# Routed experts' first layer with the gathered rows stationary and the weights moving, and W1 and W3 gathered apart

### What is the reference?

```python
x = x + attention(layernorm(x))            # not touched by the change
xf = layernorm(x)
logits = xf @ gate_w.T
scores = sigmoid(logits)
_, topk_idx = top_k(logits + expert_bias, 2)
topk_w = take_along_axis(scores, topk_idx); topk_w /= topk_w.sum(-1) + 1e-10
gatew = (one_hot(topk_idx, 16) * topk_w[..., None]).sum(1)
for e in range(16):                        # routed experts, inner width 512
    h = silu(xf @ w1[e].T + b1[e]) * (xf @ w3[e].T + b3[e])
    y = y + gatew[:, e:e + 1] * (h @ w2[e].T + b2[e])
hs = silu(xf @ sw1.T + sb1) * (xf @ sw3.T + sb3)      # shared expert, inner width 1024
y = y + hs @ sw2.T + sb2
x = x + y
```

### What does the change do?

The first layer's operands change places: the turned rows (128x128) are stationary and the weights move 512 columns at a time, so a block has 8 matmuls for W1 and 8 for W3. Its result has the block's rows on the partitions, so the bias lies along the columns: it is added by one more matmul for each of W1 and W3, whose stationary operand is a column of a one-hot table spread over 128 columns and whose moving operand is `b13`, the biases of all experts as a sum of three bf16 parts on 80 partitions (built by VectorE during the shared expert's first layer, where 8 float32 matmuls and two copies go away). The product of the two halves is written as rows (`hrow`) and turned by 4 transposes, which a new copy on ScalarE evicts to `hT`. SiLU and the product are one instruction of 512 columns each instead of four of 128. The hidden banks are two pairs by turns, and the second layer's output has one pair of banks (`psC`, `psD`) instead of two. The cast table is split into `w1_bf` and `w3_bf`; W1 is gathered once W1 of three steps before has been read, W3 and `w13b` after W3, and TensorE waits for W1 ahead of the first half and for W3 and `w13b` ahead of the second.

```diff
-    w13_bf = nc.dram_tensor("w13_bf", [NE * 128, AHEAD], BF16, kind="Internal").ap()
+    w1_bf = nc.dram_tensor("w1_bf", [NE * 128, 4096], BF16, kind="Internal").ap()
+    w3_bf = nc.dram_tensor("w3_bf", [NE * 128, AHEAD - 4096], BF16, kind="Internal").ap()
...
-    bo1 = keepf[:, k0 + 128:k0 + 128 + 4 * NBLK]
-    bo3 = keepf[:, k0 + 320:k0 + 320 + 4 * NBLK]
-    onehot = keepf[0:16, k0 + 512:k0 + 512 + NBLK]
-    assert k0 + 560 <= 1280
+    b13 = keepf[:, k0 + 128:k0 + 640].bitcast(BF16)
+    assert k0 + 640 <= 1280
+    hot3 = wsm[:, 0:48]
+    BIAS_PARTS = (0, 32, 64)
+    NBIAS_ROWS = 80
...
-    bsil = [hbuf[:, 5120:5376].bitcast(F32), hbuf[:, 5376:5632].bitcast(F32), scr8[:, 0:128], scr8[:, 128:256]]
+    hrow = hbuf[:, 5120:5632]
+    bsil = scr8[:, 0:512]
...
+    psF_b = psF[:, :].bitcast(BF16)
...
     def hidden_bank(s, w):
-        return (psA, psB, psG)[(2 * s + w) % 3]
+        return ((psA, psB), (psG, psH))[s % 2][w]
...
         def cast_ahead(x):
-            for c0 in range(0, AHEAD, AHEAD // AHEAD_DMAS):
-                c1 = c0 + AHEAD // AHEAD_DMAS
-                e.dma_start(out=w13_bf[x * 128:(x + 1) * 128, c0:c1], in_=W["w13a"][x * 128:(x + 1) * 128, c0:c1]
+            rows = slice(x * 128, (x + 1) * 128)
+            for c0 in range(0, 4096, 2048):
+                e.dma_start(out=w1_bf[rows, c0:c0 + 2048], in_=W["w13a"][rows, c0:c0 + 2048]
+                            ).then_inc(landed("ahead"), 16)
+            for c0 in range(0, AHEAD - 4096, 1536):
+                e.dma_start(out=w3_bf[rows, c0:c0 + 1536], in_=W["w13a"][rows, 4096 + c0:5632 + c0]
                             ).then_inc(landed("ahead"), 16)
...
-        def gather_hidden(s):
+        def gather_w1(s):
             b, lane = block_of(s), s % LANES
-            e.indirect_dma_start(out=W13[lane][:, 0:AHEAD], out_offset=None, in_=w13_bf,
+            e.indirect_dma_start(out=W13[lane][:, 0:4096], out_offset=None, in_=w1_bf,
                                  in_offset=bass.IndirectOffsetOnAxis(ap=widx[:, b:b + 1], axis=0),
-                                 bounds_check=lim, oob_is_err=False).then_inc(landed(f"w13_{lane}"), 16)
+                                 bounds_check=lim, oob_is_err=False).then_inc(landed(f"w1_{lane}"), 16)
+
+        def gather_w3(s):
+            b, lane = block_of(s), s % LANES
+            e.indirect_dma_start(out=W13[lane][:, 4096:AHEAD], out_offset=None, in_=w3_bf,
+                                 in_offset=bass.IndirectOffsetOnAxis(ap=widx[:, b:b + 1], axis=0),
+                                 bounds_check=lim, oob_is_err=False).then_inc(landed(f"w3_{lane}"), 16)
             e.indirect_dma_start(out=W13[lane][:, AHEAD:8192], out_offset=None, in_=W["w13b"],
                                  in_offset=bass.IndirectOffsetOnAxis(ap=widx[:, b:b + 1], axis=0),
-                                 bounds_check=lim, oob_is_err=False).then_inc(landed(f"w13_{lane}"), 16)
+                                 bounds_check=lim, oob_is_err=False).then_inc(landed(f"w3_{lane}"), 16)
...
-        e.wait_ge(*pe.of("bsel"))
+        e.wait_ge(*dve.of("b13", 1))
...
         for s in range(NBLK):
+            if s + LANES < NBLK:
+                e.wait_ge(*pe.of("bh", s, 0))
+                gather_w1(s + LANES)
             if s + 5 < NBLK:
                 e.wait_ge(*pe.of("btr", s + 1))
                 gather_x(s + 5)
             if s + LANES < NBLK:
                 e.wait_ge(*pe.of("bh", s, 1))
-                gather_hidden(s + LANES)
+                gather_w3(s + LANES)
             if 1 <= s and s - 1 + LANES < NBLK:
                 e.wait_ge(*pe.of("by", s - 1))
...
-                    if j == 21:
-                        e.wait_ge(landed("b1nat"), 16)
-                        e.wait_ge(landed("b3nat"), 16)
-                        for fc_ in range(4):
-                            e.matmul(psC[:, fc_ * NBLK:(fc_ + 1) * NBLK], b1nat[:, fc_ * 128:(fc_ + 1) * 128], onehot,
-                                     start=True, stop=True)
-                        for fc_ in range(4):
-                            m = e.matmul(psC[:, 192 + fc_ * NBLK: 192 + (fc_ + 1) * NBLK],
-                                         b3nat[:, fc_ * 128:(fc_ + 1) * 128], onehot, start=True, stop=True)
-                        m.then_inc(*pe.tick("bsel"))
...
         def block_hidden(s, w):
             w13, bank = W13[s % LANES], hidden_bank(s, w)
             if w == 0:
-                e.wait_ge(landed(f"w13_{s % LANES}"), 32 * (s // LANES + 1))
+                e.wait_ge(landed(f"w1_{s % LANES}"), 16 * (s // LANES + 1))
                 e.wait_ge(*act.of("xtev", s))
                 if s >= 2:
-                    e.wait_ge(*dve.of("hm", s - 2, 3))
-            elif s >= 1:
-                e.wait_ge(*act.of("bsi", s - 1, 3))
-            for fc in range(4):
-                m = group(bank[:, fc * 128:(fc + 1) * 128],
-                          [(w13[:, w * 4096 + dc * 512 + fc * 128: w * 4096 + dc * 512 + (fc + 1) * 128],
-                            xT[s % 2][:, dc * 128:(dc + 1) * 128]) for dc in range(NDC)])
-            m.then_inc(*pe.tick("bh", s, w))
+                    e.wait_ge(*dve.of("hm", s - 2))
+            else:
+                e.wait_ge(landed(f"w3_{s % LANES}"), 32 * (s // LANES + 1))
+            b = block_of(s)
+            group(bank[:, :], [(hot3[0:NBIAS_ROWS, b:b + 1].broadcast_to([NBIAS_ROWS, 128]),
+                                b13[0:NBIAS_ROWS, w * 512:(w + 1) * 512])], final=False)
+            group(bank[:, :], [(xT[s % 2][:, dc * 128:(dc + 1) * 128],
+                                w13[:, w * 4096 + dc * 512: w * 4096 + (dc + 1) * 512]) for dc in range(NDC)],
+                  first=False).then_inc(*pe.tick("bh", s, w))
+
+        def hidden_transpose(s):
+            e.wait_ge(*dve.of("hm", s))
+            if s >= 1:
+                e.wait_ge(*act.of("hTev", s - 1))
+            transposes([psF_b[:, fc * 128:(fc + 1) * 128] for fc in range(4)],
+                       [hrow[:, fc * 128:(fc + 1) * 128] for fc in range(4)], idbf).then_inc(*pe.tick("htr", s))
         def block_out(s):
             w2 = W2[s % LANES]
-            pc, pd = ybanks(s)
             e.wait_ge(landed(f"w2_{s % LANES}"), 16 * (s // LANES + 1))
-            e.wait_ge(*dve.of("hm", s, 3))
-            if s >= 2:
-                e.wait_ge(*dve.of("yev", s - 2))
-            group2(pc[:, :], pd[:, :], [hT[s % 2][:, fc * 128:(fc + 1) * 128] for fc in range(4)],
+            e.wait_ge(*act.of("hTev", s))
+            if s >= 1:
+                e.wait_ge(*dve.of("yev", s - 1))
+            group2(psC[:, :], psD[:, :], [hT[s % 2][:, fc * 128:(fc + 1) * 128] for fc in range(4)],
                    [w2[:, fc * 1024: fc * 1024 + 512] for fc in range(4)],
                    [w2[:, fc * 1024 + 512:(fc + 1) * 1024] for fc in range(4)]
                    ).then_inc(*pe.tick("by", s))
...
         for s in range(NBLK + 1):
             if s < NBLK:
                 block_hidden(s, 0)
+            if s >= 1:
+                hidden_transpose(s - 1)
...
+        def ht_evict(s):
+            e.wait_ge(*pe.of("htr", s))
+            if s >= 2:
+                e.wait_ge(*pe.of("by", s - 2))
+            e.copy(hT[s % 2], psF_b[:, 0:512]).then_inc(*act.tick("hTev", s))
+
         xt_evict(0)
-        e.wait_ge(*dve.of("bo3"))
+        e.wait_ge(*dve.of("b13", 1))
         for s in range(NBLK):
-            b = block_of(s)
-            for fc in range(4):
-                e.wait_ge(*pe.of("bh", s, 0))
-                if s >= 1:
-                    e.wait_ge(*dve.of("hm", s - 1, fc))
-                e.activation(bsil[fc], hidden_bank(s, 0)[:, fc * 128:(fc + 1) * 128], AF.Silu,
-                             bias=bo1[:, fc * NBLK + b: fc * NBLK + b + 1]).then_inc(*act.tick("bsi", s, fc))
+            e.wait_ge(*pe.of("bh", s, 0))
+            if s >= 1:
+                e.wait_ge(*dve.of("hm", s - 1))
+            e.activation(bsil, hidden_bank(s, 0)[:, :], AF.Silu).then_inc(*act.tick("bsi", s))
+            if s >= 1:
+                ht_evict(s - 1)
             if s + 1 < NBLK:
                 xt_evict(s + 1)
             else:
                 gates_evict(0)
-        for b4 in range(1, 4):
-            gates_evict(b4)
+        gates_evict(1)
+        ht_evict(NBLK - 1)
+        gates_evict(2)
+        gates_evict(3)
...
-            e.tensor_scalar(onehot, excol[0:16, :], rc["p"][0:16, :], None, ALU.is_equal
-                            ).then_inc(*dve.tick("onehot"))
+            e.memset(hot3, 0.0).then_inc(*dve.tick("hot30"))
+            after_own()
+            for r in BIAS_PARTS:
+                e.tensor_scalar(hot3[r:r + 16, 0:NBLK], excol[r:r + 16, :], float(r), rc["p"][r:r + 16, :], ALU.add,
+                                ALU.is_equal).then_inc(*dve.tick("hot3", r))
...
-            if j == 22:
-                e.wait_ge(*pe.of("bsel"))
-                e.tensor_copy(bo1, psC[:, 0:4 * NBLK]).then_inc(*dve.tick("bo1"))
```

(55 more changed lines are left out.)

### What does the profiler show before the change?

One profiled execution on the slowest core, in us unless ns is written; L12 is line 12 of the kernel. 1 busy time (PEld: TensorE's weight loads), 2 busy tenths in 40 slices (PEclk: granted clock), 3 DMA queues, 4 the chain that ended last, 5 costly groups with the idle time before them and its releaser, 6 DMA issues.

```text
span 875.4 us, 16699 instructions; the slowest of 8 cores (836.8 to 875.4 us)
## 1 busy us (share of the span) xinstructions
PE 720.5 (82%) x6036; PEld 424.1 (48%) x6036; DVE 393.0 (45%) x762; ACT 247.9 (28%) x508; POOL 266.9 (30%) x304
## 2 busy tenths in 40 slices
PE   1467899999799999898887598659889879878983
PEld 1233333334445444444775476547667667653331
DVE  5865734437655476321232133213332333344877
ACT  2567413354442421112232122112222222220000
POOL 0570000000010300042454255435554555314540
PEclk9879999999999999999899899889999999999997
DMA  8999999999979999988669998992792797977997
GB/s 261 261 154 107 110 117 110 105 111 122 145 109 171 140 135 116 110 210 204 155 213 252 209 248 211 266 193 89 234 240 86 222 254 242 231 170 261 304 305 306
DMA packets 54127, 163.92 MB, mean 187 GB/s; under 512 B 19817, under 2 KB 19945, under 8 KB 49440
## 3 DMA queue, kind: packets, MB, share of 16 engines
q0 software_dynamic: 39136, 115.45, 73.4%
q1 hardware_dynamic: 10368, 33.25, 10.5%
q10 hardware_dynamic: 4544, 14.16, 4.4%
HBM read 328.50 MB, written 66.58 MB: 451 GB/s over the span
## 4 chain that ended last, share of the span: by engine, by line
PE 56%; DMA 20%; issue 9%; DVE 8%; POOL 3%; ACT 3%; another core or an unknown queue 0%; DVEq 0%; SPq 0%; ACTq 0%; POOLq 0%
PE psA L539 8%; PE psB L539 7%; DMA warena<-w,hbuf 6%; DMA fmA<-y_dr,hbuf 5%; PE psG L539 4%; DMA fmA<-w,hbuf 4%; DMA warena<-w13b,hbuf 3%; PE psC L551 3%; PE psH L539 3%; PE psD L539 3%; PE psD L552 3%; PE psE L558 3%; PE psF L689 2%; PE psF L551 2%; DMA biasf<-biases 2%
## 5 line engine op out<-in xcount | busy, mean ns | idle before, releaser
L539 PE MATMUL psB<-hbuf,warena 128*128 128x128 bf16 x992 | 64.9, 223 | 13.0 <-issue 7.9
L407 POOL DMA_DIRECT2D warena<-sw x2 | 1.1, 548 | 223.7 <-PE psE L558 223.7
L539 PEld LDWEIGHTS psB<-hbuf,warena 128*128 128x128 bf16 x992 | 59.5, 100 | 19.3 <-issue 17.0
L426 POOL DMA_INDIRECT stage<-ln_dr,hbuf x24 | 24.1, 1006 | 108.8 <-DVE hbuf L1435 58.7
L499 POOL DMA_INDIRECT fmA<-y_dr,hbuf x32 | 33.7, 1053 | 54.9 <-DVE xres L1473 22.5
L1045 ACT COPY hbuf<-psE 128x1024 bf16<-128x1024 bf16 x47 | 48.3, 1027 | 2.2 <-PE psE L558 1.8
L539 PE MATMUL psA<-hbuf,warena 128*128 128x128 bf16 x512 | 35.3, 234 | 13.7 <-DMA warena<-w13b,hbuf 12.2
L558 PE MATMUL psE<-idbf,stage 128*128 128x128 bf16 x304 | 27.1, 235 | 22.8 <-DVE stage L1124 20.9
L1458 DVE SCALAR_TENSOR_TENSOR hbuf<-psB,hbuf 128x128 bf16<-128x128 f32 x32 | 9.8, 347 | 78.2 <-PE psB L539 55.3
L432 POOL DMA_INDIRECT warena<-w_bf,hbuf x31 | 30.6, 988 | 44.6 <-PE psB L539 13.4
L539 PEld LDWEIGHTS psA<-hbuf,warena 128*128 128x128 bf16 x512 | 33.8, 106 | 18.6 <-issue 16.2
(11 more groups left out here) (386 smaller groups left out, 1763.8 us busy)
## 6 DMA issues: line engine op xcount, KB each, us to landing
w_bf<-w13a POOLq DMA_DIRECT2D x64, 448.0 KB, 77.8
y_dr<-hbuf SPq DMA_DIRECT2D x16, 512.0 KB
y_dr<-pPT SPq DMA_DIRECT2D x16, 512.0 KB
out<-xres ACTq DMA_DIRECT2D x16, 512.0 KB, 9.4
y_dr<-scr SPq DMA_DIRECT2D x15, 512.0 KB
warena<-sw POOLq DMA_DIRECT2D x3, 2048.0 KB, 16.9
xres<-x_in SPq DMA_DIRECT2D x4, 1024.0 KB, 25.3
xres<-x_in ACTq DMA_DIRECT2D x3, 1024.0 KB, 18.8
```

Of the source, the lines that this page charges most:

```text
L426: e.indirect_dma_start(out=xg[s % NX], out_offset=None, in_=ln2_dr, in_offset=bass.IndirectOffsetOnAxis(ap=gidx[:, b:b + 1], axis=0), boun ...
L539: m = e.matmul(ps, l, r, start=first and i == 0, stop=final and i == n - 1)
```

### What were the times without the change?

| what | before |
|---|---|
| time, median of 3 runs | 883.21 us (882.08 to 909.37) |
| the profiled execution: its own time | 877.19 us |
| its span, slowest core (core 1) | 875.4 us (cores 836.8 to 875.4) |
| TensorE matmul busy, whole span | 720.5 us (82%), 6,036 matmuls |
| VectorE, ScalarE, GpSimd busy | 393.0, 247.9, 266.9 us |
| routed blocks, 413 to 772 us of the span: TensorE busy | 288.19 of 359 us |
| same stretch: moved by DMA | 75.11 MB, mean 209 GB/s |
| same stretch: of it instruction queues | 0.49 MB and 0.11 MB |
| HBM over the span | 328.50 MB read, 66.58 MB written |

### Did it help?

The edit cost 1.9% of the run time.

| | before | after |
|---|---|---|
| time, median | 882.64 us (881.89 to 909.37, 4 runs) | 908.28 us (896.26 to 940.82, 4 runs) |
| ratio, and 95% interval | | 1.0191 (1.0126 to 1.0255) |
| profiled execution: time, span | 877.19, 875.4 us | 896.26, 894.7 us |
| spans of cores 0 to 3 | 866.4, 875.4, 872.0, 869.0 | 886.3, 894.7, 886.0, 884.3 |
| spans of cores 4 to 7 | 867.4, 865.2, 856.7, 836.8 | 861.2, 842.7, 857.1, 838.2 |

The ratio leaves out executions in which some cores ran at a lower clock or longer than the others of the same kernel; 896.26 and 902.91 us are the two of the changed kernel that remain.

The account below looks back on a forecast made before the run. The prediction took TensorE to bound the routed stage where weights have landed, and DMA where lanes change expert. Its sum was 883 + 16 (matmul time) - 20 (issue gaps) - 10 (weight waits) = 869 us, range 850 to 893.

Parts of the forecast that it names:

- the fifth gather: Weight gathers of each block: feared to delay the queue so that the weight waits stay; part of the 909 us case.
- the hidden chain has slack: SiLU, product and copy between the layers: 512 columns each fit under the next block's halves; no cost counted.
- Matmul time, +0.55 us a block: TensorE's first layer, bias matmuls and transposes: about +0.55 us a block, +26 us over 47 blocks.
- 10 of the 26 us: Added matmul time hidden where DMA sets the pace, about two fifths of the blocks; +16 us are left.
- The "issue" gaps, -20 us: First layer's 27.4 us of short gaps, read as late instructions: most should go with 16 instructions for 64, -20 us.
- DMA waits, -10 us: TensorE's weight waits: W1 may start earlier and W3 land later, waits on W2 stay; -10 us in all.
- the other side: Strongest way to a slower kernel: gaps and weight waits stay, whole +26 us shows, 909 us; slower by over 2% 0.10.

### Why was the prediction wrong?

It foretold 869 us (850 to 893), a gain of 1.6%; the kernel became 1.9% slower, and 2.3% in a repeat. The main cause is the fifth gather a block, which came with splitting the cast table of W1 and W3. With the new layout and one table, in the same hour on the same chip, the kernel took 872.02 us, 0.9951 of the kernel before; with the split as changed 894.16 us, 1.0232; and with two tables but the old order and waits, 898.05 us in the profiled execution against 869.05 us with one table. On the four cores of one die the additional gather makes TensorE's signals to ScalarE, VectorE and GpSimd arrive late more often, by up to 5.3 us on the slowest core (9 of 47 SiLUs over 1 us late, and 11 in the repeat, against 2 with one table); the other die is hardly touched. The prediction's sum had no term for this. What failed is the step that put the new chain through ScalarE at nothing ("the hidden chain has slack"), and with it the fifth gather, whose price was thought of only as a fuller queue.

- **Matmul time, +0.55 us a block: right.** From one block's start to the next, 5.74 us before became 6.29 us, where nothing is waited for. That 10 of the 26 us would hide under DMA waits, and 16 show, no run separates.
- **The "issue" gaps, -20 us, read as instructions that come late: the sum too small, the reading wrong.** These are short stops inside a group of matmuls, with nothing awaited. They fell from 33.0 to 0.9 us on core 1. But in the kernel before, cores 4 to 7 run the same instructions with 0.3 to 0.8 us of gaps, cores 0 to 3 with 25 to 38 us. A shortage of instructions would show on all eight. The gaps belong to one die, as the late signals do, and one look at a core of the other die would have shown it. The Trainium skill (Runtime: NRT & Kernel Launch, Instruction fetch mechanics) holds that fetching is hidden by the pace at which instructions are dispatched; the 0.3 to 0.8 us of cores 4 to 7 agree.
- **DMA waits, -10 us: the number right, in part by luck.** They fell from 31.5 to 20.9 us on core 1. But with two tables and W1 gathered late, as before, core 1 had 16.7 us, against 34.4 us with one table: the likely reason is that late signals hold TensorE back and the weights land meanwhile. What gathering W1 early and needing W3 late brings is seen on cores 4 to 7: 28.7 us on average, against 34.7 us with one table.
- **"The hidden chain has slack": this step failed.** The chain is SiLU, product, transposes and the copy on ScalarE that the second layer waits for. It has slack at the durations of the instructions: on core 5 the copy is ready 1.2 us early. Against signals 3 to 5 us late it has none, since the copy stands behind the next block's SiLU. TensorE's waits for ScalarE, put at nothing, rose from 5.8 to 38.0 us on core 1. Given one block more of room the kernel took 1.0042 of the time before, on another chip, and TensorE no longer stood at the copy; but its waits for ScalarE and VectorE and its gaps still were 42 to 54 us on each late core, against 44 to 60 us in the changed kernel. So the chain decides where the price is paid, and how much more room saves is not settled.
- **The clock: not in the sum.** Behind a wait of 3.99 us matmuls started 0.43 instead of 0.22 us apart, at a granted clock of 0.50. Over the routed blocks the clock of core 1 went from 0.95 to 0.93, at most 8 us by my estimate (0.02 x 410 us).
- **The fifth gather: in the way named for the other side, with the wrong effect.** The prediction feared a fuller queue, longer weight waits and gaps that stay, 909 us in all. Waits and gaps fell. That the median of all executions is 908.28 us is chance: the two that enter the ratio took 896.26 and 902.91 us. The price is paid where TensorE and ScalarE wait for each other, not at the weights.
- **Why the layout alone gains only half a per cent:** 26 us of work come in and the gaps go out (33.0 us on core 1 before, 4.5 us with one table), which nearly cancels on the late die; on the other die there were no gaps to win, and part of the work goes into DMA waits (51 us on average over cores 4 to 7 before, 35 us with one table).

One die's spans also moved with the clock: core 5 went from 865.2 to 842.7 us, its granted clock over 413 to 800 us from 0.93 to 0.97, so that gain isn't all the change's.

Open: which part of the gather makes signals late. It brings one more GpSimd instruction a block of about 1 us, completions on its semaphore, rows of 8,192 and 6,144 bytes in place of 14,336, and a tiny packet for each row it skips. The Trainium skill (DMA: Bandwidth & Descriptors, Why a DMA increments its semaphore by 16 and not by 1) has every GpSimd DMA post 16 completions; by that page 47 gathers add 752, an estimate. The trace agrees: it has 4,720 packets under 512 B more (19,817 before, 24,537 after), which is 752 and the 128 rows of each of 31 skipped gathers (the other 16 carry 2,048 rows). No run separates these parts, and none says why one die alone is affected.

Whether recording the trace has a part in it was not tested either, and something speaks for asking. In every trace it is the late die that has fewer records of DMA completions, though all cores run the same program: in the changed kernel 4,440 to 4,917 a core on cores 0 to 3 and 7,210 to 7,277 on cores 4 to 7, with one table 4,840 to 5,061 and 6,529 to 6,542.

### What carries over to other kernels?

Count the gathers, not only their bytes: one gather more a block that moves no byte more cost 2.5% here (872.02 to 894.16 us) and, issued later, 3.3% (869.05 to 898.05 us). What the split was made for, earlier weights, was worth 6 us of DMA waits a core on the die without late signals (34.7 to 28.7 us). Before reading a gap on the slowest core, read the same rows on a core of the other die: a gap that only one die has is not explained by the program. A shorter DMA wait on a core that now waits elsewhere is no proof that the data came earlier. When a result passes through another engine and back, lengths of instructions alone don't tell whether a chain has slack; a block more of room took the wait off this chain (ratio 1.0042), but 42 to 54 us of waits and gaps a core still stood elsewhere.

### What did the runs show of the hardware?

On the four cores of one die TensorE's semaphore updates can come microseconds late in executions at an ordinary clock. In the changed kernel SiLU starts 0.15 us after its last matmul on core 5 and up to 5.3 us after on core 1, at mean clocks of 0.964 and 0.946; four updates of core 1 whose matmuls ended over 2.6 us stand within 0.25 us. On the one chip it was cores 0 to 3, on the other 4 to 7. How much depends on the kernel: on one late core of each trace, 2 and 5 of 47 SiLUs were over 1 us late with four gathers a block, and 8 to 15 with five. In the layout with matmuls of 128 columns the late cores show "issue" gaps of about half a microsecond in the middle of a group instead (33.0 us in 59 on core 1).

A gather whose rows are all skipped still costs about 1 us of GpSimd and one packet for each of its 128 rows; each gather, skipped or not, adds 16 packets more.
